# 128 rows instead of 8 in the gate matmuls of a mixture-of-experts layer

### What is the reference?

```python
x_enc = xt @ enc_w + enc_b                                  # 192 -> 64
route_prob = jax.nn.softmax(x_enc @ sw_w + sw_b, axis=-1)   # 64 -> 8
route_prob_max = jnp.max(route_prob, axis=-1)
onehot = jax.nn.one_hot(jnp.argmax(route_prob, axis=-1), E, dtype=xt.dtype)
h = jnp.einsum('td,edr->ter', xt, w1) + b1[None]            # 8 experts x 64
h = jax.nn.gelu(h, approximate=False) * onehot[..., None]
out = jnp.einsum('ter,erd->td', h, w2) + onehot @ b2
out = out * route_prob_max[:, None]
```

### What was edited?

`gate`, `gate_chunk`, `L0_pair` and `L0_b2` get 128 rows. Rows 8 to 127 are zero: those of `gate` by a memset on GpSimd in the block that computes the codes, those of the two constants in the arrays that are loaded. The matmuls L1211 and L1220 so contract over 128 rows instead of 8, and the copy to `gate_chunk` covers 128 rows. The sums are the same.

```diff
-        gate = t.sbuf("gate", [L0_EXPERTS, 1, TOKENS], st)
+        gate = t.sbuf("gate", [128, 1, TOKENS], st)
...
+            @block.gpsimd
+            def _(pool):
+                nc.gpsimd.memset(gate[:], 0.0)
...
-        turn(t, mask, gate[:, 0, :])
-        gate_chunk = t.sbuf("gate_chunk", [L0_EXPERTS, CHUNK], st)
+        turn(t, mask, gate[0:L0_EXPERTS, 0, :])
+        gate_chunk = t.sbuf("gate_chunk", [128, CHUNK], st)
...
-    a["c_L0_b2"] = f["L0_ffn_b2"].reshape(L0_EXPERTS, 1, DIM)
+    a["c_L0_b2"] = np.zeros((128, 1, DIM), np.float32)
+    a["c_L0_b2"][0:L0_EXPERTS, 0] = f["L0_ffn_b2"]
...
-    a["c_L0_pair"] = (row[None] == np.arange(L0_EXPERTS)[:, None, None]).astype(np.float32)
+    a["c_L0_pair"] = (row[None] == np.arange(128)[:, None, None]).astype(np.float32)
```

### Where does the old version spend its time?

The page is one execution under the profiler, slowest core; times in us unless marked ns, Lnnn a source line. Parts: engine busy times, 40 slices in busy tenths (PEclk is TensorE's granted clock), DMA queues, the critical chain, the costliest instruction groups (busy, mean ns, idle before and its releaser), DMA issues. The chain is left out here.

```text
span 2624.3 us, 44973 instructions
## 1 busy us (share of the span) xinstructions
PE 2055.0 (78%) x13380; PEld 1498.7 (57%) x13380; DVE 1254.2 (48%) x2868; ACT 889.3 (34%) x1905; POOL 843.9 (32%) x824
## 2 busy tenths in 40 slices
PE   9757778887975995984986667776399936999998
PEld 8512225575753783653874222224399825999987
DVE  4479971223643113564113889997422254222222
ACT  1377851123332332342223645553122212222211
POOL 0235520002111552001552167763034311444443
PEclk9669976686975996995997789998599957999999
DMA  7000000000004771003772000000377515777774
GB/s 215 21 4 0 0 0 0 0 0 7 0 0 116 211 188 33 1 0 91 207 196 47 0 1 0 0 0 0 109 213 226 152 46 172 219 226 217 226 201 126
DMA packets 96079, 228.08 MB, mean 87 GB/s; under 512 B 22529, under 2 KB 60996, under 8 KB 87652
## 3 DMA queue, kind: packets, MB, share of 16 engines
q1 hardware_dynamic: 64708, 188.24, 22.5%
q0 software_dynamic: 31296, 38.97, 8.7%
HBM read 199.21 MB, written 28.98 MB: 87 GB/s over the span
## 5 line engine op out<-in xcount | busy, mean ns | idle before, releaser
L1845 POOL DMA_INDIRECT sums<-yblock,put x161 | 256.7, 1594 | 493.2 <-DVE yblock L2108 292.3
L1918 PE MATMUL banks<-wt,hid 128*128 128x192 f32 x1932 | 334.7, 328 | 0.0
L1918 PEld LDWEIGHTS banks<-wt,hid 128*128 128x128 f32 x1932 | 315.1, 192 | 0.2
L1893 PE MATMUL banks<-xTblock,wt 128*128 128x256 f32 (+1 forms) x1464 | 267.6, 340 | 1.7 <-ACT xTblock L1964 1.2
L2098 DVE TENSOR_TENSOR hid<-sa,banks 128x512 f32<-128x512 f32 (+1 forms) x183 | 105.9, 578 | 340.2 <-ACT sa L1985 336.8
L1840 POOL DMA_INDIRECT xblock<-table,take x169 | 168.4, 996 | 283.5 <-DVE put L2074 158.9
L1985 ACT ACTIVATE sa<-banks 128x512 f32<-128x512 f32 (+1 forms) x183 | 93.2, 509 | 481.3 <-PE banks L1904 476.3
L1893 PEld LDWEIGHTS banks<-xTblock,wt 128*128 128x128 f32 x1464 | 236.7, 194 | 23.5 <-issue 1.6
L617 PE MATMUL banks<-g,consts 128*128 128x400 f32 x384 | 184.3, 570 | 60.9 <-DVE g L756 56.9
L725 POOL TENSOR_TENSOR w<-u,spreadB 128x400 f32<-128x400 f32 x192 | 192.9, 1036 | 87.2 <-ACT spreadB L696 87.2
L2108 DVE TENSOR_SCALAR yblock<-banks,gate 128x192 f32<-128x192 f32 x161 | 61.7, 414 | 292.9 <-PE banks L1918 292.9
(11 more groups left out here) (388 smaller groups left out, 3521.5 us busy)
## 6 DMA issues: line engine op xcount, KB each, us to landing
wt<-L3f_packed SPq DMA_DIRECT2D x41, 1152.0 KB, 5.8
wt<-L_packed SPq DMA_DIRECT2D x60, 576.0 KB, 4.2
wt<-L3f_packed SPq DMA_DIRECT2D x41, 576.0 KB, 5.8
wt<-L3m_packed SPq DMA_DIRECT2D x20, 1152.0 KB, 5.8
wt<-L_packed SPq DMA_DIRECT2D x20, 579.0 KB, 4.2
wt<-L3m_packed SPq DMA_DIRECT2D x20, 577.0 KB, 6.0
pixels<-pixels SPq DMA_DIRECT2D x16, 375.0 KB, 4.4
sums<-h SPq DMA_DIRECT2D x4, 1200.0 KB
```

The source lines that it names most:

```text
L1845: nc.gpsimd.indirect_dma_start(t.sums, bass.IndirectOffsetOnAxis(put[:, q:q + 1], 0), y[:, b % 2, q - column_of_block[b], :], None, comput ...
L1893: nc.tensor.matmul(bank[:, n * j:n * (j + 1)], wt[:, v, cols(base, 2 * p + j)], xT[:, v, 0, 0:n], start=(j == 0), stop=False, skip_group_c ...
L1918: last = nc.tensor.matmul(bankY[s], hid[:, m, 128 * s:128 * (s + 1)], wt[:, v, DOWN_AT + DIM * m:DOWN_AT + DIM * (m + 1)], start=(m == 0 a ...
```

### What were the times without the change?

| | before |
|---|---|
| time, median of 3 | 2628.97 us |
| the three runs | 2628.97, 2599.78, 2629.29 us |
| the profiled execution's own time | 2626.15 us |
| its span | 2624.3 us |
| mean granted TensorE clock | 0.846 |
| TensorE busy | 2055.0 us (78%) |
| TensorE weight loads | 1498.7 us (57%) |
| VectorE busy | 1254.2 us (48%) |
| ScalarE busy | 889.3 us (34%) |
| GpSimd busy | 843.9 us (32%) |

### Faster or slower?

New time over old: 0.9891, so faster.

| | before | after |
|---|---|---|
| median of 4 runs | 2627.9 us | 2586.64 us |
| lowest to highest | 2599.78 to 2629.29 us | 2581.2 to 2591.26 us |
| span of the profiled execution | 2624.3 us | 2583.0 us |
| mean granted clock | 0.846 | 0.858 |

The ratio after to before is 0.9891, with an interval of 0.9843 to 0.9939: faster by about 1.1%, some 28 us. The two medians lie 41.3 us apart, but four runs of before spread over 29.5 us by themselves, so the text goes by the ratio. Timed once more, in nine runs against 28 of the kernel before, the ratio was 0.9916 (0.9887 to 0.9945), some 22 us (medians 2591.35 and 2611.63 us).

The account below looks back on a forecast made before the run. TensorE, its work priced by its clock, was taken to bound the layer-0 feed-forward loop. Gains of 25 and 7 us made 32 at most; two thirds, 22 us, was taken, memset costing 0 to 2 us: 2607 us, range 2579 to 2632.

Parts of the forecast that it names:

- If the clock follows how much of the array is in use: Layer-0 feed-forward loop: the condition under which 128 rows hold the clock up, for 32 us at most.
- The rival: Same loop: rows don't count, the wait and short matmuls drop the clock, memset ends late; about 2632 us, no separate chance.
- still ran at the full clock: Before each down-projection: the 8 selection matmuls with 8 rows ran at 1.00 (2.4 GHz), the fall coming right after.
- 32 us at most: Layer-0 feed-forward loop: upper limit of the gain, 25 us in down-projection tiles plus 7 us in up-projections.
- 25 us for the down-projections: Down-projection tiles: 1.97 us at full clock against 3.70 us at half, 1.73 us for each of some 14.7 tiles.
- 7 us for the up-projections: Two chunks' up-projections: 5.64 us each instead of about 9.05 us.
- Two thirds, 22 us: Whole loop: share of the 32 us expected, given a low start, 100 of 128 columns and weight-load gaps.
- 0 to 2 us: New 128x1600 memset on GpSimd, beside the encoder's matmuls: its expected cost.

### Why was the prediction right?

I predicted 2607 us (2579 to 2632) and "within 2%" with a chance of 0.89, for a padding of two narrow matmuls (spreading and bias) from 8 to 128 rows. The kernel took 2586.64 us, 1.1% less than before (ratio 0.9891, 0.9843 to 0.9939).

**The main cause.** TensorE sets the time of this loop, and its granted clock sets TensorE's. In the profile of before the clock fell to 0.50 (1.2 GHz) at the end of the spreading matmuls of 8 rows, or just behind them, in each of the four chunks and was 0.65 on average; with 128 rows it was 1.00 (2.4 GHz) from the second chunk on. The same 256 matmul records took 105.7 us before and 67.6 us after. The instructions in the loop are the same, and the added rows are all zero: with the memset, the wide arrays and the wide copy kept and only the two matmuls cut back to 8 rows, the ratio to before was 1.0006 (0.9974 to 1.0038).

**"If the clock follows how much of the array is in use", 128 rows hold it up.** Right for the rows, the only thing that was varied: with both matmuls at 8 or at 32 rows the clock was at 0.50 in the down-projection of four chunks of four, with 64 in two, with 96 and 128 in none. For 32, 64 and 96 rows that is one profile each. The Trainium skill ("TensorE: Matmul & The Clock Gate", Part 1, What's actually happening) says that the clock is set by how busy the engine has been. The trace agrees only in part: in the kernel before the down-projection ran at 0.50 while TensorE was busy for 2.00 of 2.00 us.

**The rival, that rows don't count and the wait before the down-projection drops the clock.** It was wrong: with the spreading alone widened the wait of 0.91 us stayed, and the clock held in all four chunks. The trace of before speaks against it too. The spreading of its second chunk runs from 439.02 to 442.86 us, and the granted clock over its end and the start of the wait was 0.56:

```profile
441.40:443.00 1.60, 1.46 (x3) 0.26 (x2) 0.60 (x2) 0.00 (x0) 0.00 (x0) 0.56 0.00 0
```

So the clock fell near 441.6 us, before the wait began. The prediction said that the spreading "still ran at the full clock"; that holds for 439 to 441 us, not to its end. Whether the wait helps narrow matmuls to drop the clock stays open: with the wait filled by matmuls of 128 rows and all else at 8, it fell in two chunks of four instead of four.

**"32 us at most."** I had added up 25 us for the down-projections and 7 us for the up-projections, all from the clock. The profiled loop gave 38.1 us: 29.5 us in the down-projections with their bias matmuls, 7.2 us in the up-projections, and 1 us in the spreading. The sum was too small by a term that I had put at nothing, the change of row size. I took 1.97 us as a tile's time at the full clock, from the kernel before; it is 1.63 us with 128 rows, and the difference is no matter of the clock. Where a matmul of 8 rows stands between matmuls of 128, the weight load waits 0.25 us at each change. The spreading at 128 rows with the bias at 8 took 72.8 us for a loop that takes 67.6 us with both at 128: 5.2 us, close to 0.34 us for each of 16 tiles, 5.4 us.

**"Two thirds, 22 us".** I took a third off for a low start and because the down-projection uses 100 of 128 columns and has gaps for weight loads. For the profile that was too careful: the clock was low only in the first 6 us of the loop, and 1.00 in every down-projection.

**Against the timed gain the 22 us were nearly right, by luck.** The third that I took off had the wrong reason, and stands in for one that I had not seen. The loop of before was profiled at its slowest: the fall of the clock is regular, its return is not, and the same 8-row matmuls took 105.6, 93.0 and 83.9 us in three profiles, against 67.6 and 67.4 us with 128 rows. The mean of the three, 94.2 us, less 67.5 is 27 us, of which 5 us are the changes of row size and some 21 us the clock, an estimate from three profiles; the two ratios of the timed runs give 28 and 22 us. The forecast time was above the measured 2586.64 us mostly because I started too high: I took 22 us off a median of three runs (2628.97 us), while the medians of 31, 28 and 19 later runs of the kernel before were 2611.34, 2611.63 and 2618.33 us.

**The memset, "0 to 2 us".** It took 1.44 us on GpSimd beside the encoder's matmuls, and cost nothing that the timed runs show: the ratio of 1.0006 above includes it.

**What stays open.** With 8 rows the clock came back some 3 us after the fall in one chunk and only 24 us after it in another, and why isn't settled. Nor is the interleaved order: with 8 rows and the spreadings put between the up-projections I expected the clock to hold, and it was at 0.50 in every down-projection (loop 104.9 us). The narrow matmuls need not stand together to drop it.

### What carries over to other kernels?

Where TensorE bounds a loop and its granted clock is 0.50 although it is hardly ever idle, look for matmuls that contract over few rows, and try them with zero rows up to 96 or 128: here it cost no instruction in the loop, and the matmuls took as long as before or less (3.17 us instead of 3.27 us for a chunk's spreading at the full clock). Keep matmuls that follow one another at one size of rows, and price a change from the trace (here 0.17 us, half of 0.34 us for two). Take such a gain from several profiles and many runs, since one profile can show the loop at its slowest (105.6 us here, against 83.9 us in another with the same matmuls).

### What did the runs show of the hardware?

- Rows of zeros keep the granted clock up. With 120 of 128 rows zero in the spreading and bias matmuls the loop ran at 0.95, with 8 rows alone at 0.65, 0.74 and 0.82 in three profiles of the same matmuls.
- At the full clock 96 rows next to 128 cost nothing (1.64 us a tile against 1.63 us), 64 rows cost as much as 8 (1.98 and 1.97 us).
- The clock is an outcome of each run: the layer-2 attention took 160.9 us at a granted clock of 0.89 and 176.6 us at 0.78 in two executions of one program.
- Filling 2.8 us of TensorE's idle time with matmuls of 128 rows, which ended 5.4 us before the loop, didn't raise the clock at its start (8.63 us for the first up-projection against 8.67 us); the clock fell to 0.50 while they ran.
